# Reordering the node stage: result banks, bias scaling, inverses and row stores

## The diff under test

TensorE's products go in turn to four PSUM banks, and wait for the residual sum of four tiles back and no longer of two. The scaled bias is made by ScalarE in a ring of four buffers, up to four tiles ahead, and GpSimd only adds it. Roots, inverses and negated products are taken for three tiles at once (the last two groups have two), two steps behind the last tile of the group, and VectorE's statistics run one and its variances two steps later. ScalarE normalises at most two tiles in one step, after the copy. SyncE's queue stores the normalised row of tile t - 8 behind the new x of tile t; five experts are loaded between the tiles and three behind the last normalised row. `XT_RING` stays at four.

```diff
--- before.py
+++ after.py
@@ -48,6 +48,7 @@
 EXPAND_AHEAD, SEED_AHEAD, HI_AHEAD, TILES_AHEAD = 3, 7, 5, 6
 FIRST_RING, HALF_AHEAD, FIRST_EXPAND_AHEAD, FIRST_SEED_AHEAD = 5, 5, 4, 8
 XT_RING = 4
+BIASES = 4
 
 
@@ -267,7 +268,7 @@
...
         nmr2 = sb("nmr2", [P, NT], F32, c_ctx)
         aggT = sb("aggT", [P, 2, H], F32, c_ctx)
-        bias_in = sb("bias_in", [P, 2, D], F32, c_ctx)
+        bias_in = sb("bias_in", [P, BIASES, D], F32, c_ctx)
         xt = sb("xt", [P, XT_RING, D], F32, c_ctx)
 
@@ -1564,6 +1565,8 @@
...
         s_listed = sem("s_listed")
         TOK, FIRST_TOK = 6, 2
+        ROOTS = (*range(0, 22, 3), 23, NT)
+        late_bank = [agg_ps[:, 0, :], agg_ps[:, 1, :], bank7[:], bank[2][:]]
         s_tok = [sem(f"s_tok{b}") for b in range(TOK)]
 
@@ -1575,6 +1578,8 @@
...
             @block.sync
             def _(sp):
+                XT_LAG = 8
+
                 def store_x1(t):
                     sp.wait_ge(s_x1, t + 1)
@@ -1583,17 +1588,22 @@
...
                     sp.dma_start(xm_rows[t * P:(t + 1) * P, 0:D], xt[:, t % XT_RING, :]).then_inc(s_xt_st[t % XT_RING], 16)
 
+                EARLY_EXPERTS = 5
+
                 def load_expert(e):
                     sp.dma_start(fw1[:, e, :, :], f_w1[e].rearrange("(k p) h -> p k h", p=P)).then_inc(s_fw, 16)
...
                 for t in range(NT):
                     store_x1(t)
-                    if t:
-                        store_xt(t - 1)
-                    if t % 3 == 2 and t // 3 < NEXP:
-                        load_expert(t // 3)
-                store_xt(NT - 1)
+                    if t >= XT_LAG:
+                        store_xt(t - XT_LAG)
+                    if t % 4 == 0 and 0 < t <= 4 * EARLY_EXPERTS:
+                        load_expert(t // 4 - 1)
+                for t in range(NT - XT_LAG, NT):
+                    store_xt(t)
+                for e in range(EARLY_EXPERTS, NEXP):
+                    load_expert(e)
                 sp.dma_start(b1_rows[:], f_b1.rearrange("e (k p) -> (e k) p", p=P)).then_inc(s_bias, 16)
                 for e in range(NEXP):
@@ -1636,11 +1646,12 @@
...
 
                 def residual(t):
+                    y = late_bank[t % len(late_bank)]
                     dve.wait_ge(s_gnn, t + 1)
-                    dve.scalar_tensor_tensor(out=logit[:, t, :], in0=agg_ps[:, t % 2, D:D + NEXP], scalar=rdeg[:, t:t + 1],
+                    dve.scalar_tensor_tensor(out=logit[:, t, :], in0=y[:, D:D + NEXP], scalar=rdeg[:, t:t + 1],
                                              in1=x_gain[:, t, :], op0=ALU.mult, op1=ALU.add).then_inc(s_logit, 1)
                     dve.wait_ge(s_res, t + 1)
-                    dve.scalar_tensor_tensor(out=x_all[:, t, :], in0=agg_ps[:, t % 2, 0:D], scalar=rdeg[:, t:t + 1],
+                    dve.scalar_tensor_tensor(out=x_all[:, t, :], in0=y[:, 0:D], scalar=rdeg[:, t:t + 1],
                                              in1=x_all[:, t, :], op0=ALU.mult, op1=ALU.add).then_inc(s_x1, 1)
 
@@ -1651,14 +1662,16 @@
...
                     dve.bn_aggr(mv2[:, t, :], stats2[:, t, :]).then_inc(s_var, 1)
 
-                def invert(t):
-                    dve.wait_ge(s_std2, t + 1)
-                    dve.reciprocal(rstd2[:, t:t + 1], std2[:, t:t + 1]).then_inc(s_rstd, 1)
-
-                def negate(t):
-                    dve.wait_ge(s_rstd, t + 1)
-                    dve.scalar_tensor_tensor(out=nmr2[:, t:t + 1], in0=mv2[:, t, 0:1], scalar=-1.0, in1=rstd2[:, t:t + 1],
-                                             op0=ALU.mult, op1=ALU.mult).then_inc(s_nmr2, 1)
+                def invert(b):
+                    t0, t1 = ROOTS[b], ROOTS[b + 1]
+                    dve.wait_ge(s_std2, t1)
+                    dve.reciprocal(rstd2[:, t0:t1], std2[:, t0:t1]).then_inc(s_rstd, t1 - t0)
+
+                def negate(b):
+                    t0, t1 = ROOTS[b], ROOTS[b + 1]
+                    dve.wait_ge(s_rstd, t1)
+                    dve.scalar_tensor_tensor(out=nmr2[:, t0:t1], in0=mv2[:, t0:t1, 0], scalar=-1.0, in1=rstd2[:, t0:t1],
+                                             op0=ALU.mult, op1=ALU.mult).then_inc(s_nmr2, t1 - t0)
 
                 def finish_logits(n, t0, t1):
@@ -1718,23 +1731,25 @@
...
                 LOGIT_STEPS = 5
                 STEPS = LOGIT_STEPS + 11
-                PART1, PART2 = 10, 18
-                for i in range(NT + 1):
+                PART1, PART2 = 9, 18
+                for i in range(NT + 4):
                     if i < NT:
                         residual(i)
+                    for b in range(len(ROOTS) - 1):
+                        if i == ROOTS[b + 1] + 2:
+                            invert(b)
                     if 0 <= i - 1 < NT:
-                        invert(i - 1)
-                    if i < NT:
-                        statistics(i)
-                    if 0 <= i - 1 < NT:
-                        negate(i - 1)
-                    if i < NT:
-                        variance(i)
-                    if i > PART1:
-                        for n in range(2 * (i - PART1 - 1), min(STEPS, 2 * (i - PART1))):
+                        statistics(i - 1)
+                    for b in range(len(ROOTS) - 1):
+                        if i == ROOTS[b + 1] + 2:
+                            negate(b)
+                    if 0 <= i - 2 < NT:
+                        variance(i - 2)
+                    if i > PART1 + 2:
+                        for n in range(2 * (i - PART1 - 3), min(STEPS, 2 * (i - PART1 - 2))):
                             decide(n, 0, PART1)
-                    if i > PART2:
-                        for n in range(3 * (i - PART2 - 1), min(STEPS, 3 * (i - PART2))):
+                    if i > PART2 + 2:
+                        for n in range(3 * (i - PART2 - 3), min(STEPS, 3 * (i - PART2 - 2))):
                             decide(n, PART1, PART2)
                 for n in range(STEPS):
@@ -1844,18 +1859,13 @@
...
                     pool.memset(same[:, :, 0:1], 0.0).then_inc(s_eidx, 1)
 
-                pool.wait_ge(s_b2g, 16)
                 pool.wait_ge(s_xback, 16 * NT)
-                pool.wait_ge(s_scaled, 1)
                 for t in range(NT + 1):
                     if t == CONST_AT:
                         constants()
                     if t < NT:
-                        wait_count(pool, s_res, t - 1)
-                        pool.tensor_scalar(bias_in[:, t % 2, :], b2g, degr[:, t:t + 1], None, ALU.mult).then_inc(s_bias_in, 1)
-                    if t:
-                        pool.wait_ge(s_bias_in, t)
-                        pool.tensor_tensor(x_all[:, t - 1, :], x_all[:, t - 1, :], bias_in[:, (t - 1) % 2, :], ALU.add).then_inc(s_res, 1)
+                        pool.wait_ge(s_bias_in, t + 1)
+                        pool.tensor_tensor(x_all[:, t, :], x_all[:, t, :], bias_in[:, t % BIASES, :], ALU.add).then_inc(s_res, 1)
                 for k in range(XT_RING):
                     pool.wait_ge(s_xt_st[k], 16 * len(range(k, NT, XT_RING)))
@@ -1865,14 +1875,15 @@
...
             @block.scalar
             def _(actv):
-                def copy_aggT(t):
-                    actv.wait_ge(s_aggT_ps, t + 1)
-                    wait_count(actv, s_gnn, t - 1)
-                    actv.activation(aggT[:, t % 2, :], bank[t % 2][:], ACT.Copy).then_inc(s_aggT, 1)
-
-                def root(t):
-                    actv.wait_ge(s_var, t + 1)
-                    actv.activation(std2[:, t:t + 1], mv2[:, t, 1:2], ACT.Sqrt, bias=eps2_col[:], scale=1.0 + EPS).then_inc(s_std2, 1)
+                def copy_aggT(r):
+                    actv.wait_ge(s_aggT_ps, r + 1)
+                    wait_count(actv, s_gnn, r - 1)
+                    actv.activation(aggT[:, r % 2, :], bank[r % 2][:], ACT.Copy).then_inc(s_aggT, 1)
+
+                def root(b):
+                    t0, t1 = ROOTS[b], ROOTS[b + 1]
+                    actv.wait_ge(s_var, t1)
+                    actv.activation(std2[:, t0:t1], mv2[:, t0:t1, 1], ACT.Sqrt, bias=eps2_col[:], scale=1.0 + EPS).then_inc(s_std2, t1 - t0)
 
                 def normalise(t):
@@ -1880,13 +1891,33 @@
...
                                     scale=rstd2[:, t:t + 1]).then_inc(s_xt, 1)
 
-                for i in range(NT + 2):
-                    if i < NT:
-                        copy_aggT(i)
-                    if 0 <= i - 2 < NT:
-                        root(i - 2)
-                    if 0 <= i - 2 < NT:
-                        normalise(i - 2)
+                def bias(t):
+                    if t < NT:
+                        wait_count(actv, s_res, t + 1 - BIASES)
+                        actv.activation(bias_in[:, t % BIASES, :], b2g, ACT.Copy, scale=degr[:, t:t + 1]).then_inc(s_bias_in, 1)
+
+                actv.wait_ge(s_b2g, 16)
+                actv.wait_ge(s_scaled, 1)
+                turned = 2
+                ready = []
+                for t in range(BIASES):
+                    bias(t)
+                    if t < turned:
```

(38 more changed lines are left out.)

## What the kernel has to compute

```python
# x: (3125, 256); 50000 edges, sorted by dst
x_i, x_j = xn[dst], xn[src]                       # xn = layernorm(x)
h = relu(concat([x_i, x_j - x_i]) @ W1 + b1)      # 512 hidden
msg = h @ W2 + b2
gnn = segment_sum(msg, dst) / (deg + 1e-8)
x = x + gnn
xn = layernorm(x) * gamma + beta
logits = xn @ Wr + br                             # 8 experts, top 2, softmax
y = sum over the chosen e of w_e * (gelu(xn @ fW1[e] + fb1[e]) @ fW2[e] + fb2[e])
out = x + y
```

## The kernel as it stood

| What | Value |
|---|---|
| median of three runs | 901.42 us |
| profiled execution: its own time, and its span | 901.05 us, 899.3 us |
| TensorE busy in the span | 847.7 us (94%) |
| TensorE busy of each 8 us window from 608 to 648 us | 8.00 us |
| ScalarE busy in the window 616 to 624 us | 4.39 us |
| VectorE busy in the windows 616 to 624 and 640 to 648 us | 5.04 and 6.80 us |
| GpSimd busy in the window 616 to 624 us | 7.51 us |
| share of the DMA engines' time, 616 to 624 and 640 to 648 us | 0.97 and 0.95 |
| DMA issue of one tile's x, from issue to landing, median | 4.3 us |
| VectorE: one residual sum 128x256, one statistics | 476 and 427 ns |
| VectorE: one inverse, one negated product | 155 and 224 ns |
| GpSimd: scaled bias and its addition, 128x256 each | 929 and 726 ns |

### One profiled run, no edit

One profiled execution on the slowest core, in us unless ns is written; L12 is line 12 of the kernel. 1 busy time (PEld: TensorE's weight loads), 2 busy tenths in 40 slices (PEclk: granted clock), 3 DMA queues, 4 the chain that ended last, 5 costly groups with the idle time before them and its releaser, 6 DMA issues. The chain is left out here.

```text
span 899.3 us, 16689 instructions
## 1 busy us (share of the span) xinstructions
PE 847.7 (94%) x4164; PEld 672.6 (75%) x4165; DVE 644.3 (72%) x1762; ACT 640.1 (71%) x1398; POOL 600.2 (67%) x615
## 2 busy tenths in 40 slices
PE   9988999999999989988989888889999999999997
PEld 5446888778888758665756666668888999999996
DVE  6947999989999867877868878756894554455453
ACT  4426888888899879988989999845564555555553
POOL 2227777777777777777777777559304677776864
PEclk9998999999999989999999999999999999999999
DMA  8557888778887788778788788728852344443444
GB/s 252 170 167 225 254 240 243 239 240 250 242 241 243 230 274 235 244 243 246 240 243 235 231 241 236 213 67 279 259 132 55 60 73 72 76 77 62 83 66 50
DMA packets 90974, 169.24 MB, mean 188 GB/s; under 512 B 17608, under 2 KB 56910, under 8 KB 90840
## 3 DMA queue, kind: packets, MB, share of 16 engines
q0 software_dynamic: 43696, 122.35, 49.9%
q1 hardware_dynamic: 46232, 44.79, 16.8%
q10 hardware_dynamic: 944, 0.92, 0.4%
HBM read 146.98 MB, written 21.43 MB: 187 GB/s over the span
## 5 line engine op out<-in xcount | busy, mean ns | idle before, releaser
L997 POOL DMA_INDIRECT gath<-q_rows,idx_t x408 | 390.2, 956 | 136.8 <-issue 88.1
L1054 DVE SCALAR_TENSOR_TENSOR h_lo<-bank,h_hi 128x512 fp32r<-128x512 f32 x366 | 243.9, 683 | 56.5 <-ACT h_hi L1226 53.1
L1226 ACT ACTIVATE h_hi<-bank 128x512 fp32r<-128x512 f32 x366 | 216.0, 595 | 35.4 <-PE bank L1369 20.7
L1210 ACT ACTIVATE bank<-gath 128x512 f32<-128x512 f32 x366 | 219.8, 603 | 21.0 <-DMA gath<-q_rows,idx_t 15.8
L1368 PE MATMUL bank<-p_hi,ohT 128*128 x366 | 154.2, 421 | 28.6 <-ACT bank L1210 21.5
L1426 PE MATMUL agg_ps<-h_hi,oh 128*128 128x512 f32 x408 | 163.6, 401 | 2.9 <-DVE h_lo L1054 2.9
L1427 PE MATMUL agg_ps<-h_lo,oh 128*128 128x512 f32 x408 | 162.7, 399 | 0.0
L1369 PE MATMUL bank<-p_lo,ohT 128*128 x366 | 145.7, 398 | 0.0
L1368 PEld LDWEIGHTS bank<-p_hi,ohT 128*128 128x128 f32 x366 | 70.0, 191 | 72.3 <-issue 58.3
L1989 POOL DMA_INDIRECT out<-y_out,sca_i x56 | 91.0, 1625 | 41.6 <-issue 15.9
L2093 PE MATMUL bank<-tokT,fw_now 128*128 128x128 f32 x896 | 109.3, 275 | 0.8 <-ACT tokT L2049 0.8
(11 more groups left out here) (279 smaller groups left out, 1118.4 us busy)
## 6 DMA issues: line engine op xcount, KB each, us to landing
rows_sb<-rel_blocks SPq DMA_DIRECT2D x102, 128.0 KB, 4.4
fw<-in_L_ffn_W SPq DMA_DIRECT2D x16, 512.0 KB, 5.0
gath<-q_rows,idx_t POOLq DMA_INDIRECT x408, 4.4
q_rows<-q_buf SPq DMA_DIRECT2D x25, 256.0 KB, 2.8
out<-x_all SPq DMA_DIRECT2D x28, 128.0 KB, 4.2
x_all<-in_x SPq DMA_DIRECT2D x25, 128.0 KB, 2.7
xm_rows<-xt SPq DMA_DIRECT2D x25, 128.0 KB, 3.9
x_all<-in_x SPq DMA_DIRECT2D x2, 640.0 KB, 10.3
```

The source lines that it names most:

```text
L997: pool.indirect_dma_start(out=gath[:, j % RING, :], out_offset=None, in_=q_rows[:, :], in_offset=bass.IndirectOffsetOnAxis(ap=idx_t[:, j:j ...
L1054: dve.scalar_tensor_tensor(out=h_lo[:, j % LO_RING, :], in0=z_of(slot0, j), scalar=0.0, in1=h_hi[:, j % HI_RING, :].bitcast(F32), op0=ALU. ...
L1210: actv.activation(z_of(slot0, j), gath[:, j % RING, :], ACT.Copy).then_inc(s_seed, 1)
L1226: actv.activation(h_hi[:, j % HI_RING, :], z_of(slot0, j), ACT.Relu).then_inc(s_hi, 1)
```

## Forecast, written ahead of the run

The prediction took TensorE to bound the node stage and summed 901.4 + 1 (start) - 1 (pace) + 6 (stalls) + 5 (end of the stage) = 912.4 us. It predicted 912.5 us, range 905 to 921.

## Timing with the edit

Change in run time: +1.6%.

The changed kernel took 916.76 us (median of 9 runs, 911.69 to 921.19) against 901.75 us before (10 runs, 899.46 to 905.3): a ratio of 1.016, with a 95% interval of 1.0132 to 1.0189, some 15 us more. The profiled execution took 919.07 us, 2.3 us over its median, with a span of 917.3 us; the spans differ by 18.0 us, and nearly all of that lies in the node stage and the listing behind it: GpSimd's first gather of the expert stage begins at 696.83 us, and began at 678.64 us, while the first transposition of the node stage begins at 592.78 us, and began at 592.12 us.

What follows compares the result with a forecast made beforehand.

Steps and rivals of the forecast that it cites:

- The main cause: Node stage: a store eight tiles behind with four buffers makes ScalarE's normalisation wait ahead of TensorE's copy; 6 us.
- The lead and the chain: Node stage: TensorE's next product is due after about 4.9 us, but store, landing, normalisation and copy take 6.6 us.
- five even stalls: Node stage: TensorE stalls 1.7 us once in three tiles, five times; 8.5 us, or about 5 us with landings nearer 3 us.
- the 6 us of the sum: Node stage: the amount taken for TensorE's stalls, between estimates of 8.5 us and about 5 us.
- strongest way to the other side: Node stage: stores land in 2 us, ScalarE's waits fit the lead, smoother pace gives 900 us; chance of faster 0.06.
- 2.22 us a tile: Node stage: TensorE's time for one tile, with full windows and no work taken from it by the change.
- the end of the stage: Behind the last product: the last root waits behind tile 22's normalisation, some 7.3 us against 2.3 us; adds 5 us.
- 1 us of loss at the start: Node stage start: ScalarE must wait for the degrees and scale a bias ahead of the first copy; about 1 us lost.
- The evener pace: Node stage: shorter lists on VectorE and GpSimd bring back an estimated 1 us of uneven pace.
- That the saved work bought little: Node stage: TensorE bounds it, so shorter lists on VectorE and GpSimd buy little, an estimated 1 us.

## Looking back

### Why the prediction was right on the direction and the mechanism, and a little low

**The main cause, right.** The prediction said that storing a row eight tiles behind, while the ring of normalised rows stays at four, makes ScalarE wait for a landing ahead of the copy that TensorE needs. With six buffers in place of four and nothing else of the order changed the kernel took 903.9 us; with four buffers and a lag of six tiles 904.0 us; the changed kernel took 916.8 us and the kernel before 901.8 us. So the coupling of lag and ring, by which ScalarE waited 19.9 us for stored rows and TensorE 7.9 us for ScalarE's copy, is the main cause, 12.8 of the 15 us.

**The lead and the chain, right in form, wrong in the landing.** The lead is the time from the end of one product to the start of the third behind it; the chain is residual sum, two issues on SyncE's queue, landing, normalisation and copy. The prediction set 4.9 us of lead against a chain of 6.6 us with a landing of 3.9 us, the median of before, and so five even stalls. Most rows landed in about 2.1 us (the medians of the five kernels in the new order were 2.0 to 2.4 us), which leaves TensorE almost untouched; only rows issued behind a 1 MB expert load took 5 us. There were four stalls, not five, with 2.71, 0.85, 1.40 and 2.89 us of idle TensorE, 7.9 us in all for the 6 us of the sum, each in the wake of a load. With the five early experts loaded ahead of the first tile the largest stall inside the stage was 0.49 us and the kernel took 908.0 us. That the forecast of 6 us came near 7.9 us is in part luck: with the median landing as measured, 2.1 us, the forecast's own chain is 4.8 us and gives no stall at all. Its strongest way to the other side, stores that land in 2 us and a kernel of 900 us, came true for most rows and failed on the few behind a load. The Trainium skill, page "DMA: Bandwidth & Descriptors", section "Queues, rings and completion order", says that on each DMA engine the descriptors of a ring are taken in order, and that a transfer's semaphore increment lands only after every earlier write from that engine. By that rule a row queued behind a load counts as landed only behind the load's share of the same engines, and the 5.1 us against 2.1 us agree.

**The clock, not in the sum.** The prediction held TensorE to 2.22 us a tile throughout. Behind the two longest stalls the product took 3.66 and 3.65 us for 1.95 us, the granted clock in the window from 624 to 632 us being 0.79, which mixes the 2.4 GHz level with the 1.2 GHz one. The next product came 3.93 us later instead of 2.22 us in one case, and in the other the work behind the last product began 3.08 us after that product's start instead of 1.64 us with six buffers: about 3.2 us more. Behind the last product TensorE again had to wait, 2.62 us for the late choice, and the two products of the ranking and the first filler matmuls behind them ran at low clock (granted clock 0.58 from 674 to 678 us). So TensorE came 3.3 us behind the first mark to the products of the list, against 2.0 us before, and from the first mark to the list it took 14.6 us, against 13.3 us. With the early experts loaded first the same showed again: 2.96 us of wait and 14.7 us for the marks, against 1.64 and 13.2 us with six buffers. This term, some 4 to 5 us, had no place in the forecast; with the stalls that were 1.9 us longer it is why the time came out over 912.5 us although the end of the stage was priced 2 us too high. The Trainium skill, page "TensorE: Matmul & The Clock Gate", section "HAM oscillation — how this bites in real kernels", tells of a kernel whose TensorE falls back to the slow clock each time when short groups of matmuls wait for a DMA; the rows here show the same fall, by way of ScalarE's copy.

**The end of the stage, right in sign, too large.** 5 us more were forecast between the last residual and the last part of the choice, because the last root stands behind a normalisation whose buffer waits for a store. Measured: 5.30 us for 2.27 us, 3.0 us more. With six buffers, when nothing waits for a store, it is 4.23 us; so about 2 us belong to the new order itself, and 1.1 us to the store. By the lists, what the new order puts there are variances two steps behind, roots and inverses three steps behind the last tile of their group, and choice steps of the middle tiles in VectorE's last steps; no run takes these apart. The landing of 3.9 us was again the part mis-sized.

**The start and the pace.** 1 us of loss at the start, where ScalarE scales a bias ahead of the first copy, was about right: with six buffers and full clock the first product starts 2.17 us behind the first transposition, and did so 1.31 us behind it before. The evener pace was forecast to give 1 us and gives 2.1 us (54.56 for 56.65 us over the 25 products), once no store is waited for, with six buffers. In the profiled execution of the changed kernel the first product was at half clock too, and the second came 4.41 us after it for 2.32 us.

**That the saved work bought little** held: GpSimd's 22 us and VectorE's 9 us were off the path, as TensorE's full windows said.

**Left open.** With the stalls away the kernel is still 0.2% slower than before, 2.3 us. The start, the pace and the end add up to 0.9 - 2.1 + 2.0 = 0.8 us of it. Part of the rest may be TensorE's clock at the hand-over from the edge stage, which is unchanged by the edit: it was low in the profiles of the changed kernel, of the lag of six and of the early loads, and for a while in that of the lag of seven, and full in those of before and of six buffers. Single profiles can't tell whether the change has a part in that. The mean granted clock of whole executions says a little more: it was 0.983 over ten with six buffers and 0.986 over 23 of the kernel before on the same chip, where an execution with 0.01 less took about 3 us more. By these figures an estimate of 1 us of the 2.3 us goes with a lower clock. Over ten executions with a lag of seven tiles and thirteen of the kernel before beside them, on another chip, the two clocks were equal, 0.983, so the change need not be what lowers it.

### What to carry to other kernels

When a store is moved later than the instruction that fills its buffer, the ring must grow with the difference. Here the store moved seven tiles later, from one behind to eight, and the normalisation only four or five copies later in ScalarE's list; two buffers more were enough to end the waits. Each tile of lag takes a tile from the lead, each buffer gives one back, and the lead must hold the chain of issue, landing and what is queued ahead in the DMA ring, by the longest landing and not the median. An in-order engine that feeds the bottleneck should meet no DMA wait ahead of its feeding instruction. Price a stall of TensorE as the idle time and the slow product behind it.

### What was not expected of the hardware

- TensorE's clock fell behind single idles of 1.90, 2.71 and 2.89 us (products of 3.15, 3.66 and 3.65 us for 1.95 us), and not behind those of 0.85 and 1.40 us (2.05 us). An idle of 2.2 us at the end of the edge stage was followed by full clock in the kernels of before and of six buffers, and by a lower clock within 2 us in the four others. The same length of idle can go either way.
- The median landing of a 128 KB row store fell from 3.9 to 2.1 us, while one issued 1.8 us behind the start of a 1 MB load took 5 us: what was queued ahead of the store counted for more than its own size.
